# Rows of turned maxima by DMA between the loads, and a new order of steps, in the layers' attention

**Profiler page.** One profiled execution on the slowest core, in us unless ns is written; L12 is line 12 of the kernel. 1 busy time (PEld: TensorE's weight loads), 2 busy tenths in 40 slices (PEclk: granted clock), 3 DMA queues, 4 the chain that ended last, 5 costly groups with the idle time before them and its releaser, 6 DMA issues. The chain is left out here.

```text
span 4822.9 us, 87128 instructions
## 1 busy us (share of the span) xinstructions
PE 3719.6 (77%) x33692; PEld 1735.0 (36%) x33692; DVE 3076.4 (64%) x6261; ACT 2596.0 (54%) x3527; POOL 747.3 (15%) x736
## 2 busy tenths in 40 slices
PE   5999999958676886578765886758866788658879
PEld 2555555525432233322322223322233223232236
DVE  4666666651357974489555993569745895559931
ACT  3555555443244774367552773547734576527743
POOL 2433333410121001300013001110013000130000
PEclk9999999967787997889977997779978899779989
DMA  1000000012123212412114221242123221242201
GB/s 51 5 10 13 1 5 1 1 60 76 59 67 84 44 29 72 112 39 44 30 58 116 50 43 49 57 97 46 33 71 97 49 50 25 63 116 43 50 20 31
DMA packets 238821, 237.14 MB, mean 49 GB/s; under 512 B 23438, under 2 KB 209482, under 8 KB 237258
## 3 DMA queue, kind: packets, MB, share of 16 engines
q1 hardware_dynamic: 238410, 231.48, 19.5%
HBM read 137.55 MB, written 93.43 MB: 48 GB/s over the span
## 5 line engine op out<-in xcount | busy, mean ns | idle before, releaser
L1258 ACT ACTIVATE probs<-psum 128x1024 f32<-128x1024 f32 x1472 | 1468.7, 1024 | 547.9 <-PE psum L1194 537.5
L1273 DVE TENSOR_REDUCE mp<-psum 128x1 f32<-128x400 f32 (+1 forms) x3072 | 1602.8, 570 | 185.8 <-PE psum L1164 158.2
L1164 PE MATMUL psum<-kst,qst 57*128 57x400 bf16 (+1 forms) x3072 | 548.7, 352 | 376.3 <-DVE mp L1273 298.1
L1207 PE MATMUL psum<-probs,v_ctx 128*9 128x256 f32 (+1 forms) x9984 | 762.5, 385 | 1.5 <-ACT probs L1258 1.5
L1194 PE MATMUL psum<-qst,kst 57*128 57x256 bf16 (+1 forms) x5888 | 603.2, 285 | 54.4 <-ACT probs L1258 42.1
L798 DVE TENSOR_REDUCE mp<-psum 128x2 f32<-128x928 f32 (+1 forms) x256 | 287.5, 1123 | 303.9 <-PE psum L617 303.3
L311 POOL TENSOR_SCALAR rstd<-mv 128x2 f32<-128x2 f32 x84 | 18.8, 224 | 2927.9 <-DVE mv L337 2927.5
L1194 PEld LDWEIGHTS psum<-qst,kst 57*128 57x128 bf16 (+1 forms) x5888 | 181.8, 97 | 663.6 <-issue 417.7
L1242 ACT ACTIVATE qst<-psum 1x512 bf16<-1x512 f32 x416 | 241.4, 580 | 298.5 <-PE psum L1180 293.5
L1286 DVE TENSOR_REDUCE nm<-psum 128x2 bf16<-128x512 f32 x448 | 290.2, 693 | 169.9 <-PE psum L1171 167.3
L1164 PEld LDWEIGHTS psum<-kst,qst 57*128 57x128 bf16 x3072 | 153.3, 94 | 601.2 <-DVE mp L1273 463.2
(11 more groups left out here) (199 smaller groups left out, 4727.8 us busy)
## 6 DMA issues: line engine op xcount, KB each, us to landing
kst<-k_ctx_parts SPq DMA_DIRECT2D x192, 350.2 KB
qst<-q_parts SPq DMA_DIRECT2D x416, 56.0 KB
k_ctx_parts<-hi_layers SPq DMA_DIRECT2D x72, 300.0 KB, 4.5
k_ctx_parts<-mid_layers SPq DMA_DIRECT2D x72, 200.0 KB, 3.8
kst<-k_self_parts SPq DMA_DIRECT2D x192, 56.0 KB
q_parts<-hi_layers SPq DMA_DIRECT2D x24, 384.0 KB, 2.6
l_moe_w<-in_L_w SPq DMA_DIRECT2D x32, 256.0 KB, 2.7
W<-in_layers SPq DMA_DIRECT2D x7, 1155.0 KB
```

The lines of the kernel that those rows point to most:

```text
L1164: mm = pe.matmul(psum[:, bank(n + hh), 0:cut[c + 1] - cut[c]], qst[rows, r, j, qt * P:(qt + 1) * P], kst[rows, r, j, cut[c]:cut[c + 1]], s ...
L1207: mm = pe.matmul(psum[VW * c:VW * c + VC, AB, 0:S], v[0:n, b, t, 4 * quad + c, :], probs[0:n, m % NP, (2 * hh + j) * S:(2 * hh + j + 1) * ...
L1258: act.activation(probs[0:n, s % NP, :], psum[0:n, slot(("step", s)):slot(("step", s)) + 2, :].rearrange("p a n -> p (a n)"), ACT.Exp, scal ...
L1273: dve.tensor_reduce(mp[:, u % 2, 2 * j + qt, hh, c:c + 1], psum[:, bank(n + hh), 0:cut[c + 1] - cut[c]], op=ALU.max, axis=AX.X).then_inc(m ...
```

**Timings so far.**

- time, median of 3: 4791.17 us (4786.59 to 4791.57)
- the profiled execution's own time: 4824.81 us
- its span: 4822.9 us
- PE busy, of the span: 3719.6 us, 77%
- DVE busy: 3076.4 us, 64%
- ACT busy: 2596.0 us, 54%
- DVE L1273, maxima of the long attention, x3072: 1602.8 us, mean 570 ns
- DVE L1286, maxima of the short one, x448: 290.2 us, mean 693 ns
- ACT L1258, exp, x1472: 1468.7 us, mean 1024 ns
- ACT L1242, row copies, x416: 241.4 us, mean 580 ns

**Computes.**

```python
def _attn(q, k, v, mask):
    scores = jnp.einsum('bqhd,bkhd->bhqk', q, k) / np.float32(np.sqrt(HD))
    scores = jnp.where(mask[:, None, None, :], jnp.float32(-jnp.inf), scores)
    w = jax.nn.softmax(scores, axis=-1)
    return jnp.einsum('bhqk,bkhd->bqhd', w, v)

for i in range(NL):                                  # NL = 6
    xn = _adaln(x, noise_emb, n1_w[i], n1_b[i])
    ...
    a = _attn(q, k, v, src_mask).reshape(B, L, D) @ so_w[i].T      # 256 keys
    x = x + a
    ...
    a = _attn(q, k, v, ctx_mask).reshape(B, L, D) @ co_w[i].T      # 1601 keys
    x = x + a
    ...
```

**Change tried.** The row of turned maxima no longer goes from PSUM straight into the q operand by two copies of ScalarE: one copy of 65 partitions puts it into a buffer of two places, and a DMA takes it from there. The same queue issues the loads, so units are now loaded 2 (long) or 3 (short) ahead, each load behind the row of an earlier unit. The step offsets of maxima, turnings, output copies and products change, and ScalarE does an output copy before a row copy that is due in the same step.

```diff
         if long:
-            EARLY, TURN_AT, COPY_AT, TURN_O_AT = 4, 10, KT + 1, KT + 4
-            pv_at = [3, 3] + [t + 2 for t in range(2, KT)]
+            EARLY, TURN_AT, COPY_AT, TURN_O_AT = 5, 8, KT + 2, KT + 3
+            pv_at = [t + 3 for t in range(KT)]
         else:
-            EARLY, TURN_AT, COPY_AT, TURN_O_AT = 2, 0, 4, 5
+            EARLY, TURN_AT, COPY_AT, TURN_O_AT = 4, -1, 4, 6
             pv_at = [3, 3]
...
-        turn_at = {KT * (u - 1) + TURN_AT: u for u in range(1, UNITS)}
+        turn_at = {KT * (u - 1) + TURN_AT: u for u in range(1, UNITS) if KT * (u - 1) + TURN_AT >= 0}
+        turn_first = [u for u in range(UNITS) if u not in turn_at.values()]
...
-        order = [("row", 0)]
+        order = [("row", u) for u in turn_first]
...
+        LOADS_AHEAD = 2 if long else 3
             @block.sync
             def _(sp):
-                for u in range(UNITS):
+                def load(u):
...
+                def rows(u):
+                    sp.wait_ge(shift_ready, u + 1)
+                    sp.dma_start(qst[0:65:64, u % RING, :, :].rearrange("p j n -> p (j n)"), srow[0:65:64, u % 2, :]).then_inc(rows_in[u % 2], 16)
+
+                for u in range(LOADS_AHEAD):
+                    load(u)
+                for u in range(UNITS):
+                    rows(u)
+                    if u + LOADS_AHEAD < UNITS:
+                        load(u + LOADS_AHEAD)
+                for h in range(2):
+                    sp.wait_ge(rows_in[h], 16 * (UNITS // 2))
...
                 def score(s):
                     if t == 0:
-                        pe.wait_ge(shift_ready, 2 * u + 2)
+                        pe.wait_ge(rows_in[u % 2], 16 * (u // 2 + 1))
...
                 for u, g in max_first:
-                    if u == 1 and g == 0:
-                        turn_max(0)
+                    if g == 0 and u - 1 in turn_first:
+                        turn_max(u - 1)
                     max_pair(u, g)
...
                 def rows(u):
                     act.wait_ge(max_row, u + 1)
-                    r = u % RING
-                    for hh in range(2):
-                        act.activation(qst[64 * hh:64 * hh + 1, r, :, :].rearrange("p j n -> p (j n)"),
-                                       psum[64 * hh:64 * hh + 1, slot(("row", u)), :], ACT.Copy).then_inc(shift_ready, 1)
+                    wait(act, rows_in[u % 2], 16 * (u // 2))
+                    act.activation(srow[:, u % 2, :], psum[0:65, slot(("row", u)), :], ACT.Copy).then_inc(shift_ready, 1)
...
+                    if s in copy_at:
+                        copy_o(copy_at[s])
                     if s in turn_at:
                         rows(turn_at[s])
-                    if s in copy_at:
-                        copy_o(copy_at[s])
```

More of the change, by code:

```diff
@@ L201, in build_program @@
     rows_cleared = sem("rows_cleared")
+    rows_in = [sem("rows_in0"), sem("rows_in1")]
     with nc.Block() as block:
@@ L1059, in attention @@
     def attention(bufs, NK, k_dram, v, o_tok):
-        kst, qst, probs, mp, nm, oT, rec, zeros = bufs
+        kst, qst, probs, mp, nm, oT, rec, zeros, srow = bufs
         KTS = key_tiles(NK)
@@ L1127, in wait_slot @@
                 if kind == "row":
-                    eng.wait_ge(shift_ready, 2 * (n + 1))
+                    eng.wait_ge(shift_ready, n + 1)
                 else:
@@ L1220, in _ @@
                 for u, g in max_first:
-                    if u == 1 and g == 0:
-                        turn_max(0)
+                    if g == 0 and u - 1 in turn_first:
+                        turn_max(u - 1)
                     max_pair(u, g)
+                for u in turn_first:
+                    if ("max", u + 1, 0) not in [("max", *x) for x in max_first]:
+                        turn_max(u)
                 for s in range(LAST + 1):
@@ L1249, in copy_o @@
                     act.activation(oT[:, u % 2, :], psum[:, AB, 0:S], ACT.Copy).then_inc(o_copied, 1)
-                rows(0)
+                for u in turn_first:
+                    rows(u)
                 for s in range(LAST + 1):
@@ L1587, in build_program @@
     zeros = sb(st, "zeros", [65, 2 * S], BF16)
-    bufs = (kst, qst, probs, mp, nm, oT, rec, zeros)
+    srow = sb(st, "srow8", [65, 2, 2 * S], BF16)
+    bufs = (kst, qst, probs, mp, nm, oT, rec, zeros, srow)
     def operand_buffers(st, tag):
```

**Outcome.** The edit saved 2.5% of the run time.

The changed kernel takes 4668.62 us (median of 4 runs, 4664.19 to 4678.77) where the kernel before takes 4791.37 us (4 runs): a ratio of 0.9747, with a 95% interval of 0.9729 to 0.9766. That is 122.7 us less.

What follows compares the result with a forecast made beforehand. VectorE was taken to bound the long attention, and a chain through ScalarE, with no engine full, the short one. Gains of 67 us (long) and 85 us (short) sum to 152 us, giving 4640 us, range 4575 to 4720.

Steps and rivals of the forecast that it cites:

- Long: VectorE bounds it, and the doubled products and the turning cost it bubbles: Long attention: VectorE bounds the 18.40 us unit; spreading products removes the 0.42 us bubble, earlier turning about half of 0.46.
- Long: 0.7 x 16 x 6 = 67 us: Long attention: 0.7 us less per 18.4 us unit, over 16 units and six attentions, gives 67 us.
- Long: one row copy fewer is off the path: Long attention: ScalarE's one row copy fewer is off the path that VectorE bounds; no gain counted.
- Short: the halved row copies, the output copy ahead of them and the later turning open the chain: Short attention: these open the 4.35 us chain of row copies, output copy, turning, products, scores, exp; 0.95 us less per unit.
- Short: 3.4 us a unit: Short attention: a unit goes from 4.35 to 3.4 us, with VectorE needing about 3.2 and ScalarE 2.84.
- Short: the load path has about 4.5 us for a bit over one unit of lead: Short attention: new path of row copy, row DMA, load three units ahead and its maxima takes about 4.5 us.
- The start, 3 us each: Short attentions: three units of maxima before the first scores lengthen each start by some 3 us, 21 us in all.
- the short term: Seven short attentions: 0.95 x 16 x 7 = 106 us gained, less 21 us for longer starts, gives 85 us.
- the long term: Six long attentions: 0.7 us gained per unit over 16 units each, 67 us.
- The rival by which the change would lose: Short attention: late loads behind rows make units 4.9 us, 62 us more; without long gain 4870 us; chance of slower 0.08.

**Why the prediction was right in sign and size, and which steps missed.**

Forecast were 4640 us and a gain of 152 us; measured were 4668.62 us and 122.7 us. The main cause of the gain is in the short attention. There a chain from ScalarE's row copy through the output copy, turning, products and scores to the next exp took 4.35 us a unit; the change opens it, and a unit takes 3.65 us. With it went most of the falls of TensorE's clock: 19.6 us at 1.2 GHz in each short attention behind the first division, and 0.5 us after the change. Seven short attentions went from 86.3 to 74.4 us each in the traces. The rest is 51 us from the six long attentions, where VectorE's idle pieces shrank.

- **Long: VectorE bounds it, and the doubled products and the turning cost it bubbles.** Right in mechanism. With the products always three steps behind, the bubble of 0.42 us is gone. That of the turning was to be halved; it went from 0.46 to 0.33, by 0.13 us. The unit went from 18.40 to 17.76 us, 0.64 where 0.7 was forecast.
- **Long: 0.7 x 16 x 6 = 67 us.** This term was too large. The traces show 8.5 us per attention, 51 us. Only 13 intervals between the divisions of the 16 units recur at the steady pace, 8.4 us in all (239.2 to 230.8). The first division comes 1.2 us earlier and the last two intervals take 1.1 us more (24.6 after 23.6), which cancels. With the long attention's old order put back and the rows by DMA kept, the kernel took 31.1 us more on the same chip.
- **Long: one row copy fewer is off the path.** Missed by a little. With only the row by one copy and DMA, and all of the old order, the long unit went from 18.40 to 18.29 us and a long attention from 324.4 to 321.7, about 16 us over six; on top of the new order the row by DMA gave 0.9 us each.
- **Short: the halved row copies, the output copy ahead of them and the later turning open the chain.** The chain was the right one, but the parts were taken as one step. They are substitutes. With the one copy and DMA, in the old short order, the unit took 3.61 us and the attention 71.9; with the new order alone and both copies kept, 3.65 us and 73.1. Together they took 74.4, and 72.5 once the loads were issued one unit earlier. The halved copy shortens a link by 0.74 us; the new order takes that link off the path, where halving it is worth nothing. So it is by time too: with the long attention's new order in each, either alone took 0.970 of the kernel before on its chip, both together 0.975, and 0.972 with the loads earlier.
- **Short: 3.4 us a unit.** This step failed. After the chain through ScalarE the next one was not counted: TensorE's second pair of first-pass scores waits for VectorE's maxima of the first (0.70 us), and then the turning, both products and the scores stand before the next pair, 3.65 us in all. With the two products in two steps the unit fell to 3.30 us where no load was late, which shows this chain. That kernel as a whole was no faster than the changed one (ratios to the kernel before 0.9762 and 0.9747, their intervals overlap), as more units waited for their loads and the clock fell more often.
- **Short: the load path has about 4.5 us for a bit over one unit of lead.** The mechanism was named and priced at nothing in the sum. TensorE did meet loads that had not landed, 0.2 to 1.0 us at a time, which made single units of 4.0 to 4.9 us, the longest of them with a fall of the clock. With one load more ahead these waits and these units were gone and the kernel took 4655.09 us where the changed one took 4669.82, 14.7 us less.
- **The start, 3 us each.** Too small by half: the first division came 6.0 us later (27.2 us after 21.2).
- **Why the short term still came out near (85 forecast, 83 in the traces).** By luck: errors cancelled. Forecast for one short attention were 0.95 x 16 = 15.2 us less 3 us. In the traces the first division comes 6.0 us later, the nine intervals behind it take 34.1 us after 42.7, 8.6 less, and the last six 13.1 after 22.4, 9.3 less; the sum is 11.9. The last units are fast because their maxima are long done, the other side of the longer start. Of the 8.6 us the steadier, shorter chain gives 9 x 0.70 = 6.3. Another 3.5 come from the clock: the 4.35 us before were read from a stretch at 2.4 GHz, while the mean of these nine units was 4.74 us, as in four or five of the first twelve units the clock fell to 1.2 GHz and the unit took about 1 us more. Late loads take back 1.2.
- **The clock.** That the falls go with the slower chain is borne out, though not shown by an experiment that changes the clock alone: in the nine units behind the first division the clock fell 23 times in the seven short attentions before, and twice in 42 short attentions of kernels with a unit of 3.61 or 3.65 us, both times behind a late load. (With the two products in two steps, where more loads were late, it fell five times in seven.) In one unit at 2.4 GHz TensorE stood idle for 0.87 and 0.56 us of 4.35 before; with only the row by DMA for 0.56 and about 0.14 of 3.61, with the new order alone for 0.70 of 3.65. The Trainium skill, page "TensorE: Matmul & The Clock Gate", section "A second HAM failure mode: psum-queue depth-cycling", tells of a kernel in which frequent short idle pieces between groups of matmuls made the clock swing between its two levels. These traces agree for the kernel before: with idle pieces of 0.87 and 0.56 us in each unit, 11.2 us of these nine units were at the lower level.

Of the 29 us by which the gain was overstated, 16 lie in the long term. The other 13 are the short one's, if the timed runs gained 122.7 less 51, about 72 us, there. One load more ahead gives 14.7 us, so the other errors of the short term nearly cancel.

The share of the clock in the timed gain stays open, as the trace of the kernel before is of an execution of 4824.81 us, 33 us above its median of 4791. Of these 33 us, 23 lie outside the attentions, where the kernels on the faster chip took 2246 to 2250 us and those on the slower one 2266 to 2279, whatever was changed in the attention; so these are most likely the chip's and not the change's. The granted clock of the timed runs gives an estimate for the rest. On the faster chip it was 0.892 to 0.898 in eight runs of the kernel before, of 4780 to 4801 us, and 0.896 to 0.899 for the changed one, which makes about 1006 and 953 us at 1.2 GHz, a difference of 53 us. In the two traces it is 1059 and 943 us, a difference of 116. At 0.31 us lost per us at 1.2 GHz (3.5 us for 11.2) that is about 16 us of the timed gain in place of 36 in the traces. So in the timed runs the shorter chain and the long attention's smaller bubbles most likely make up most of the gain.

The rival by which the change would lose, loads so late that a short unit takes 4.9 us, was met in single units only, and never on average. Its time was not added up rightly either: 62 us more than 4791 are 4853; 4870 comes out only with the longer starts counted too.

**What to carry to other kernels.**

Two changes that act on the same chain do not add: price each alone and then together, by asking what the second is worth once the first has taken its link off the path. When a chain is opened, walk every engine's fixed order once more for the next one, here TensorE and VectorE alternating over three PSUM banks, before taking the busiest engine's time as the new pace. A load queued behind a transfer that waits for a result cannot be issued before that result is there, as the loads behind the rows here; count its lead in units of the new, faster pace.

**What the runs showed of the hardware that was not expected.**

- A ScalarE copy of 65 partitions x 512 from PSUM took 593 ns, one of a single partition 580 ns: 65 rows at once cost 13 ns more than one, so the two copies into partitions 0 and 64 cost almost twice as much as the one. The Trainium skill, page "VectorE: DVE Perf Modes", section on the TRN2 errata, gives 172 cycles plus one per element at 1.2 GHz for PSUM to SBUF; an estimate from it is 570 ns, within 4% of the traces.
- In two traces of the changed kernel TensorE waited for a load 25 times in short attentions past their first 15 us, 0.2 to 1.0 us at a time. The clock fell to 1.2 GHz four times in these stretches, for 3.4 us each, and each time about 2 us after such a wait; after the other 21 it stayed at 2.4 GHz. With one load more ahead there was no such wait and no such fall. A short attention with three waits of 2.2 us in all and one fall took 76.5 us, the same one without them 72.5.
- The parts outside the attention, unchanged in all kernels, took 2246 to 2250 us on one chip and 2266 to 2279 us on the other, 1% of that part.
